# A loop over pairs: spectra, mixing and columns interleaved in a Fourier layer

**Profile.** How to read it: one execution, slowest core, us unless ns; L and a number is a source line. 1 busy time by engine, 2 the same in 40 slices (tenths; PEclk the granted TensorE clock), 3 DMA queues, 4 the chain that set the end, 5 groups by cost and what they waited for, 6 DMA issues and landing times.

```text
span 3213.6 us, 76223 instructions
## 1 busy us (share of the span) xinstructions
PE 2654.2 (83%) x27698; PEld 1971.4 (61%) x27698; DVE 1656.5 (52%) x3197; ACT 1208.0 (38%) x2142; POOL 559.9 (17%) x811
## 2 busy tenths in 40 slices
PE   5979796979897979798989797889897985777677
PEld 4858584547675855476758554767675554554554
DVE  4545464435454544355545443555554456567576
ACT  1525262515352525253535252434353542322131
POOL 1122123112212123122121230212122310000000
PEclk8979797979898979788888898889898997988888
DMA  5534343226253532262525322526262320000000
GB/s 123 136 107 118 106 121 99 68 36 175 85 146 91 136 105 69 36 170 70 158 74 153 88 69 55 158 63 171 63 169 74 93 53 7 1 1 8 1 1 7
DMA packets 184694, 278.31 MB, mean 87 GB/s; under 512 B 54032, under 2 KB 142112, under 8 KB 183536
## 3 DMA queue, kind: packets, MB, share of 16 engines
q1 hardware_dynamic: 124016, 186.14, 22.0%
q0 software_dynamic: 60288, 86.97, 9.8%
HBM read 118.48 MB, written 85.98 MB: 64 GB/s over the span
## 4 chain that ended last, share of the span: by engine, by line
PE 64%; issue 12%; DVE 12%; DMA 10%; ACT 2%; SPq 1%; POOL 0%; DVEq 0%; ACTq 0%; POOLq 0%
PE z_bank L510 14%; PE z_bank L495 13%; PE r_bank L524 7%; PE r_bank L472 6%; DMA T<-U 5%; PE h_bank L535 4%; PE p_bank L518 4%; DMA vd<-VS 3%; PE p_bank L456 2%; PE d_bank L899 2%; PE p_bank L542 2%; PE h_bank L485 2%; DMA UT<-VS 2%; PE a_bank L957 1%; DVE SG L650 1%
## 5 line engine op out<-in xcount | busy, mean ns | idle before, releaser
L510 PEld LDWEIGHTS z_bank<-pix_t,UT 80*128 80x128 f32 x4096 | 573.5, 203 | 87.2 <-issue 41.4
L510 PE MATMUL z_bank<-pix_t,UT 80*128 80x128 f32 x4096 | 580.5, 288 | 28.8 <-ACT VS L560 15.9
L564 ACT ACTIVATE X<-z_bank,conv_b 128x512 f32<-128x512 f32 x512 | 352.5, 689 | 555.2 <-PE z_bank L510 555.2
L654 DVE TENSOR_TENSOR XT_low<-p_bank,XT_high 128x512 fp32r<-128x512 f32 x384 | 265.6, 692 | 480.9 <-ACT XT_high L576 480.9
L373 POOL DMA_DIRECT2D T<-U x384 | 246.9, 643 | 932.0 <-ACT U L573 914.6
L495 PE MATMUL z_bank<-XS,conv_r 128*128 128x512 f32 x1152 | 381.7, 441 | 28.6 <-DVE XS L620 14.0
L620 DVE TENSOR_TENSOR XS<-X,XS 128x512 fp32r<-128x512 f32 (+1 forms) x512 | 352.9, 689 | 17.6
L560 ACT ACTIVATE VS<-h_bank 128x256 f32<-128x256 f32 x160 | 61.5, 384 | 796.8 <-PE h_bank L485 687.6
L472 PE MATMUL r_bank<-SG,W 32*32 32x32 f32 x12800 | 191.7, 224 | 166.2 <-issue 164.2
L618 DVE CAST XS<-X 128x512 fp32r<-128x512 f32 (+1 forms) x512 | 254.4, 497 | 113.7 <-PE z_bank L495 113.2
L495 PEld LDWEIGHTS z_bank<-XS,conv_r 128*128 128x128 f32 x1152 | 197.2, 197 | 172.3 <-ACT X L564 85.5
(11 more groups left out here) (183 smaller groups left out, 3169.7 us busy)
## 6 DMA issues: line engine op xcount, KB each, us to landing
UT<-vd SPq DMA_DIRECT2D x240, 320.0 KB
vd<-VS POOLq DMA_DIRECT2D x96, 512.0 KB, 5.8
vd<-VS SPq DMA_DIRECT2D x64, 512.0 KB, 6.2
T<-U SPq DMA_DIRECT2D x384, 80.0 KB
T<-U POOLq DMA_DIRECT2D x384, 80.0 KB, 6.3
W<-in_spec_w SPq DMA_DIRECT2D x128, 200.0 KB, 8.1
XP<-in_x_pix SPq DMA_DIRECT2D x4, 1024.0 KB, 5.1
X<-in_x_planes SPq DMA_DIRECT2D x16, 256.0 KB, 9.4
```

What stands on the lines that cost most here:

```text
L510: mm = pe.matmul(zb[:, 128 * r:128 * r + 128], UT[0:80, c % UT_SLOTS, r, 128 * (a % 2):128 * (a % 2) + 128], pix_t[:, :], start=False, sto ...
L564: act.activation(X[:, g, 4 * u:4 * u + 4, :], z_banks[Z_AT[stage] % 2][:, :].rearrange("p (r w) -> p r w", r=4), ACT.Gelu, bias=conv_b[:, ...
L654: copy = dve.tensor_tensor(low, bank[:, :].rearrange("p (r n) -> p r n", r=4), high, ALU.subtract)
```

**Timings so far.**

| what | value |
|---|---|
| median of 3 runs | 3207.45 us |
| lowest, highest | 3205.13, 3236.96 us |
| time of the profiled execution | 3215.26 us |
| its span | 3213.6 us |
| busy: TensorE (PE) | 2654.2 us, 83% |
| busy: VectorE (DVE) | 1656.5 us, 52% |
| busy: ScalarE (ACT) | 1208.0 us, 38% |
| busy: GpSimd (POOL) | 559.9 us, 17% |
| mean granted TensorE clock | 0.869 |
| chain that ended last: PE, issue, DVE, DMA | 64%, 12%, 12%, 10% |

**Reference program.**

```python
def _spectral_conv(x, w):                 # x: (64 images, 32, 64, 64)
    x_ft = rfft2(x, norm='ortho')
    out = einsum('bixy,ioxy->boxy', x_ft[:, :, :20, :20], w)
    out_ft = zeros(...).at[:, :, :20, :20].set(out)
    return irfft2(out_ft, s=(64, 64), norm='ortho')

x = coords @ fc0_w + fc0_b
for sw, cw, cb in four layers:
    x = gelu(_spectral_conv(x, sw) + einsum('bchw,oc->bohw', x, cw) + cb)
x = gelu(x @ fc1_w + fc1_b) @ fc2_w + fc2_b
```

**Change tried.** The stage list gets a loop over pairs: in step i it holds the spectrum of pair i of half 1 (or the lift of pair i), the mixing of pair i - 1 and the columns of pair i - 2 of half 0. The spectra of half 0 and the conv of unit 1 stay ahead of the loop, and the columns of half 1 come behind it; in layer 0 the first splits and convs stand between. Columns of half 0 use the two h banks alone, since the p banks hold spectra; half 1 alternates between h and p banks as before. The loads of UT chunks 1 to 3 are put ahead of SyncE's stores of half 1. The planes of X load once the first coordinate rows are copied, and GpSimd clears XS at the start of a quarter in VectorE's place.

```diff
--- before.py
+++ after.py
@@ -41,24 +41,23 @@
         yield 0, "coord_spec", n, 0
     for layer in range(LAYERS):
         last = layer == LAYERS - 1
-        if layer == 0:
-            for i in range(PAIRS):
-                yield layer, "lift", i, 0
-        else:
+        if layer > 0:
             for i in range(PAIRS):
                 yield layer, "spec", 0, i
             yield layer, "conv", 1, 0
-            for i in range(PAIRS):
-                yield layer, "spec", 1, i
-        for i in range(PAIRS):
-            yield layer, "mix", i, 0
+        for i in range(PAIRS + 2):
+            if i < PAIRS:
+                yield (layer, "lift", i, 0) if layer == 0 else (layer, "spec", 1, i)
+            if 1 <= i <= PAIRS:
+                yield layer, "mix", i - 1, 0
+            if i >= 2:
+                yield layer, "cols", 0, i - 2
         if layer == 0:
             for n in range(2):
                 yield layer, "split", n, 0
                 yield layer, "conv", n, 0
-        for half in range(2):
-            for i in range(PAIRS):
-                yield layer, "cols", half, i
+        for i in range(PAIRS):
+            yield layer, "cols", 1, i
         for n in range(UNITS):
             if n + 2 < UNITS:
                 yield layer, "split", n + 2, 0
@@ -295,12 +294,21 @@
                 load_weights(0, piece)
 
             sp.wait_ge(h_emptied, q * H_USES + 2)
+            sp.sem_inc(sp_begun, 1)
+
+            sp.wait_ge(p_emptied, q * P_USES + 2 + P_AT[(0, "coord_rows", 0, 0)] + 1)
             for g in range(GROUPS):
                 src = d["x_planes"][bass.ds(q, 1), g, :, :]
                 sp.dma_start(X[0:16, g, :, :], src.rearrange("a p (r w) -> (a p) r w", r=32)).then_inc(planes_in, 16)
             for layer in range(LAYERS):
 
                 for half in range(2):
+                    if half == 1:
+
+                        for b in range(BATCHES):
+                            sp.wait_ge(vs_out[b], (q * LAYERS + layer) * 32 + 16)
+                        for c in range(1, UT_SLOTS):
+                            sp.dma_start(UT[0:80, c, :, :], vd[0, :, 16 * c:16 * c + 16, :]).then_inc(v_in[c], 16)
                     for ky in range(MODES):
                         at = COLS_AT[(layer, "cols", half, ky // 2)] + 1
                         if half == 0 and ky % 2 == 0:
@@ -311,12 +319,6 @@
                             sp.sem_inc(sp_begun, 1)
                             sp.wait_ge(v_odd, q * COLS_USES + at)
                             store_v(sp, half, ky // 4)
-                for c in range(1, UT_SLOTS):
-                    if c == 1:
-
-                        for b in range(BATCHES):
-                            sp.wait_ge(vs_out[b], (q * LAYERS + layer) * 32 + 16)
-                    sp.dma_start(UT[0:80, c, :, :], vd[0, :, 16 * c:16 * c + 16, :]).then_inc(v_in[c], 16)
                 for n in range(1, UNITS + 4):
                     if n % 2 and UT_SLOTS + n // 2 < CHUNKS:
                         c = UT_SLOTS + n // 2
@@ -351,6 +353,9 @@
                              (y_free, 2), (zeroed, len(zeroed_buffers))):
             pool.sem_inc(slots, count)
         with pool.Fori(0, QUARTERS) as q:
+
+
+            pool.memset(XS[:, :, :, :].bitcast(F32), 0.0).then_inc(xs_cleared, 1)
             for layer in range(LAYERS):
                 for half in range(2):
                     for ky in range(MODES):
@@ -477,12 +482,13 @@
                     pe.wait_ge(mix_emptied, q * MIX_USES + 2 + MIX_AT[(layer, "mix", b, 0)] + 1)
                     at = COLS_AT[stage]
                     for kyh in range(2):
-                        if a or b >= 2:
-
-                            pe.wait_ge((v_even, v_odd)[kyh], q * COLS_USES + at - 1)
+
+                        before_it = b - 1 if a == 0 else PAIRS + b - 2 if b >= 2 else PAIRS - 1 if b == 0 else -1
+                        if before_it >= 0:
+                            pe.wait_ge((v_even, v_odd)[kyh], q * COLS_USES + at - a * PAIRS - b + before_it + 1)
                         pe.sem_inc(small_begun, 1)
                         rows = slice(64 * kyh, 64 * kyh + 64)
-                        pe.matmul(cols_banks[b % 2][kyh][:, 0:256], cols_t[rows, :],
+                        pe.matmul(cols_banks[a * b % 2][kyh][:, 0:256], cols_t[rows, :],
                                   SG[rows, b, 256 * a:256 * a + 256], start=True, stop=True).then_inc(cols_filled, 1)
                 elif kind == "conv":
                     at = Z_AT[(layer, "z", a, 0)]
@@ -557,7 +563,7 @@
 
                         for left in (vs_out[ky // 4], first_even[ky // 4]):
                             act.wait_ge(left, (q * LAYERS + layer) * 32 + (16 if left is vs_out[ky // 4] else 32))
-                    act.activation(VS[:, ky, :], cols_banks[b % 2][0][:, 0:256], ACT.Copy).then_inc(v_even, 1)
+                    act.activation(VS[:, ky, :], cols_banks[a * b % 2][0][:, 0:256], ACT.Copy).then_inc(v_even, 1)
                 elif kind == "z":
                     act.wait_ge(z_filled, q * Z_USES + Z_AT[stage] + 1)
                     g, u = unit(a)
@@ -630,15 +636,12 @@
 
                         for left in (vs_out[ky // 4], first_odd[ky // 4]):
                             dve.wait_ge(left, (q * LAYERS + layer) * 32 + (16 if left is vs_out[ky // 4] else 32))
-                    dve.tensor_copy(VS[:, ky, :], cols_banks[b % 2][1][:, 0:256]).then_inc(v_odd, 1)
+                    dve.tensor_copy(VS[:, ky, :], cols_banks[a * b % 2][1][:, 0:256]).then_inc(v_odd, 1)
                     continue
                 if stage not in P_AT:
                     continue
                 bank = p_banks[P_AT[stage] % 2]
                 dve.wait_ge(p_filled, q * P_USES + P_AT[stage] + 1)
-                if kind == "coord_rows" and a == 0:
-
-                    dve.memset(XS[:, :, :, :].bitcast(F32), 0.0).then_inc(xs_cleared, 1)
                 if kind == "coord_rows":
                     copy = dve.tensor_copy(T0[:, a, :, :].rearrange("p n j -> p j n"), bank[:, 0:320].rearrange("p (j n) -> p j n", j=J))
                 elif kind == "coord_spec":
```

**Predicted.** TensorE was taken to bound the kernel without being full. Net 8 us plus 1.5 for the clock, 9.5 times sixteen, is 152 us; with 4 us at the quarters' starts, 3207 - 156 = 3051 us, range 2980 to 3130.

**Effect.** The kernel now needs 4.8% less time.

The kernel after the change takes 3060.78 us (median of 4 runs, 3055.07 to 3069.30), against 3213.56 us for the kernel before in the same comparison. The ratio is 0.9516, with a 95% interval of 0.9458 to 0.9573.

What follows compares the result with a forecast made beforehand.

Steps and rivals of the forecast that it cites:

- The columns' stretch: Columns of both halves, each pass: 19.4 us becomes 9.0 with half 0's columns spread through the mixing, a gain of 10.4.
- Issue time: TensorE's wait for instructions in the mixing, 10.3 us per layer: half, 5 us, hides while spectra and columns run.
- The loop's growth: The loop takes up the other 7.3 us of columns; with 5 us of issue time hidden, it grows 2.4 us.
- the net 8 us a pass: Columns' gain of 10.4 us less 2.4 us of loop growth, in each of sixteen passes (four layers, four quarters).
- the 24.1 us before: Stretch of one layer before the change, taken as second spectra and mixing, TensorE busy 13.13 us, clock 0.60.
- The clock in the first pixel units: First pixel units, 12.5 us at clock 0.63, would be 7.9 at 1.00; a third counted, 1.5 us a pass.
- The start of a quarter: TensorE waits 4.1 us behind VectorE's clear and copy; the clear on GpSimd returns about 1 us, 4 in all.

**Why the prediction was right in the sum, and which terms were mis-sized.**

The forecast was 3051 us, 156 less than the 3207 before; measured were 3060.78 against 3213.56, 153 less. The main cause is the new place of half 0's columns (the column transforms of the first half of the mixed spectra): most of the 20 direct loads from VS into UT and the five stores of VS to DRAM that follow them now go out during the mixing instead of between mixing and pixel units. With TensorE's order kept and only these transfers held back to the loop's end, the kernel took 3168.67 us, so 108 us were lost. Without any interleaving, but with the rest of the change, it took 3183.53 us: of about 123 us that the interleaving gave, 15 were left, with overlapping intervals. In layers 1 to 3 the stretch from the mixing's end to the first pixel unit took 19.6 to 20.2 us in all five kernels whose transfers start only at or behind the loop's end, whatever else they did, and 12.0 to 12.7 us in the three where most of them go out earlier. The spectra's place adds to it: with them put ahead of the loop, 34 us were lost.

- **The columns' stretch, forecast to fall by 10.4 us a pass.** From the mixing's end to the first pixel unit it fell by 8.0 us in layers 1 to 3 (20.0 to 12.0) and 9.7 in layer 0 (25.5 to 15.8). The size was near. The forecast took all ten pairs of half 0 into the mixing, but two of them came behind its end, about 1.5 us at its 0.73 us a pair, which moves from this term to the loop's growth. The reason was too narrow: the forecast named the stores of VS that half 1's copies wait for. With half 1 copied into another buffer in the order of before, so that no copy waited for a store there, the kernel took 3207.11 us, ratio 0.9967; the wait moved to the first pixel unit, where TensorE stood 90.4 us in all for the direct loads. The transfers as a row had to move, not one wait.
- **Issue time, forecast to be half hidden, 5 us a pass.** TensorE's waits for issue in mixing and columns fell from 164.2 to 74.8 us, 5.6 us a pass. In the mixing before, runs of 125 to 127 matmuls, each with its weight load, stood between gaps of 1.8 to 2.2 us, and one instruction queue moved 4.00 MB in 244 packets, 16 KB each. The Trainium skill, "Runtime: NRT & Kernel Launch", section "Instruction fetch mechanics", says that instructions are refilled in 16 KiB blocks of 256; the packets and the runs agree (125 to 127 pairs are 250 to 254 instructions). Hidden issue time is no gain by itself: with the transfers held back it was lowest, 52.1 us, and most of the gain was gone.
- **The loop's growth, forecast as 2.4 us in every pass** (7.3 less 5 is 2.3). First spectrum to the mixing's end grew by 0.1 us in layers 1 to 3 (36.7 to 36.8) but by 9.6 in layer 0 (27.9 to 37.5). So the net 8 us a pass held in layers 1 to 3 alone, and layer 0 gained nothing: 95 us in all where 8 times sixteen is 128. This term was mis-sized because it counted layer 0 like the others and left the loop's own clock out. From the first to the last matmul of the mixing the granted clock rose from 0.60 to 0.89 in layers 1 to 3, and in layer 0 it was 0.59 before and 0.57 after. Why layer 0's loop stayed near the lower level is open. With spectra and lifts ahead of the loop, layer 0's pass took 49.8 us instead of 53.3 while the kernel as a whole took 3095.09 us. The forecast also read the 24.1 us before as second spectra and mixing; its 810 matmuls are the 800 of the mixing and only ten others. No term hangs on that.
- **The clock in the first pixel units, forecast 1.5 us a pass.** The first eight units fell by 32.5 us over sixteen passes, 2.0 each. TensorE's idle time in them hardly changed (27 and 30 us in all); its busy time fell from 408.3 to 373.2 us as the mean granted clock rose from 0.80 to 0.90. With the transfers held back they took 438.1 us at 0.81, as long as before (435.4), so this gain went with the shorter wait ahead of them.
- **The start of a quarter, forecast 4 us, all from the clear.** This term failed most: the three turns and the head of the kernel fell by 33 us. With the order of before and the rest of the change the kernel took 3183.53 us, 28 us below before. The wait of 4.1 us behind "clear and copy" was read as work of VectorE. VectorE had idled 10.67 us for issue ahead of the clear at the first turn, while the load of X's planes ran, and TensorE's own issue time at the turns, 13.5 us in all (3.3 after), was left out. With only the planes put back early, the turn grew from 17.0 to 25.5 us and VectorE idled 8.63 us for issue again, with no clear on it; what was left for the clear was 2 us of a turn. That the load held up the instructions themselves is inferred. The same page and section of the Trainium skill says that a taken branch out of the present pages forces a fetch before execution goes on; the idle time at the turn agrees, and its length here followed the planes' load.

So the sum came out by luck, from two errors of nearly equal size: the layers gave 33 us less than their net term (95 for 128), the turn of the quarter, with the head of the kernel, 29 us more (33 for 4). The clock term and small changes elsewhere make up the rest.

Left open: what the late planes are worth in the whole time. With them early the kernel took 3072.69 us, only 12 us more, with overlapping intervals, though the turns alone lost 25 us; layer 0's passes were 2.2 us shorter each in that profile.

**What to carry to other kernels.**

Where a stage produces data that must leave and come back before the next one starts, time the whole row of transfers from the first product to the first use: here an interleaving that started it early paid, while another buffer for one wait only moved the wait. Idle time that a profile calls issue, just behind a loop's turn, is worth a look at what large load is issued there. Check what waits behind an issue time before counting its hiding as a gain. Count the passes that differ (a first layer, a turn) as terms of their own.

**What the runs showed of the hardware.**

A load of 1 MB issued by SyncE at the turn of a loop coincided with 8.6 to 10.7 us of idle issue time on VectorE, at three turns in each of two kernels; with the load issued after VectorE's first copy there was none. The 16 KB instruction packets around the turn took 1.85 and 1.68 us in the kernel before, 0.97 and 0.96 us after.

The granted clock did not follow how full TensorE was in one stretch alone. Layer 0's loop of the second quarter, after (start, end and length in us; busy time and count of TensorE's matmuls, its weight loads, VectorE, ScalarE and GpSimd; clock; DMA share; GB/s):

```profile
628.90:666.20 37.30, 32.95 (x913) 18.34 (x913) 14.74 (x27) 3.06 (x8) 7.47 (x11) 0.56 0.23 59
```

It was busy 32.95 of 37.30 us at a clock of 0.56, mostly the lower level (1.2 GHz), while the mixing of layer 2, with the transfers held back to the loop's end, was busy 20.66 of 24.10 us at 1.00, the upper level (2.4 GHz). At a lower clock the same work fills more time (before, a pixel unit's eight matmuls took 1.71 us just behind the columns, in a stretch at 0.63, and 0.89 us later, at 1.00), so a high busy share is no sign of a high clock.
